# Order of the token stage and of the carry pass in a selective scan over images

**Trace summary.** How to read it: one execution, slowest core, us unless ns; L and a number is a source line. 1 busy time by engine, 2 the same in 40 slices (tenths; PEclk the granted TensorE clock), 3 DMA queues, 4 the chain that set the end, 5 groups by cost and what they waited for, 6 DMA issues and landing times.

```text
span 1435.7 us, 45893 instructions; the slowest of 8 cores (1430.2 to 1435.7 us)
## 1 busy us (share of the span) xinstructions
PE 1313.5 (91%) x19992; PEld 927.7 (65%) x19992; DVE 846.7 (59%) x1338; ACT 664.9 (46%) x1506; POOL 433.1 (30%) x665
## 2 busy tenths in 40 slices
PE   5899999998999998889989999999898999888897
PEld 5877863455557865557888778534555578554577
DVE  2512248949962369994453222598698524799654
ACT  2344314446654446654333443144466543566451
POOL 7000000006763126664220000000266540486541
PEclk9999999999999999989989999999999999899999
DMA  5000000001000010020010000000100000100001
GB/s 84 2 1 1 1 1 0 1 1 26 4 3 3 3 24 3 4 46 3 13 34 2 1 1 1 0 0 1 24 4 4 3 2 2 24 4 4 2 3 45
DMA packets 25734, 13.86 MB, mean 10 GB/s; under 512 B 24704, under 2 KB 25280, under 8 KB 25408
## 3 DMA queue, kind: packets, MB, share of 16 engines
q1 hardware_dynamic: 24336, 10.62, 3.7%
q10 hardware_dynamic: 1200, 0.30, 0.2%
HBM read 4.57 MB, written 3.15 MB: 5 GB/s over the span
## 4 chain that ended last, share of the span: by engine, by line
PE 77%; DVE 13%; issue 5%; ACT 2%; DMA 1%; DVEq 1%; ACTq 0%; SPq 0%; PEldq 0%
PE bank L905 9%; PE bank L666 7%; PE bank L654 7%; PE bank L888 5%; PE bank L848 5%; PE bank L813 5%; PE bank L714 4%; PE bank L834 4%; PE bank L740 4%; PE bank L752 4%; DVE arena L1378 4%; PE bank L786 4%; PE bank L634 3%; PE bank L527 3%; DVE r L1458 3%
## 5 line engine op out<-in xcount | busy, mean ns | idle before, releaser
L1206 POOL TENSOR_TENSOR arena<-wsuf,arena 128x96 f32<-128x96 f32 x256 | 125.1, 507 | 398.6 <-ACT wsuf L1082 398.6
L1458 DVE TENSOR_TENSOR r<-a,tri 128x768 f16<-128x768 f16 x256 | 212.4, 831 | 6.7 <-PE bank L813 6.7
L382 POOL TENSOR_TENSOR arena<-arena 128x384 f32<-128x384 f32 x128 | 148.9, 1163 | 132.3 <-ACT arena L1108 117.1
L1108 ACT ACTIVATE arena<-bank 128x384 f32<-128x384 f32 x256 | 126.0, 492 | 132.8 <-PE bank L813 132.3
L1206 POOL TENSOR_TENSOR arena<-ecum,arena 128x96 f32<-128x96 f32 x256 | 116.1, 476 | 126.5 <-PE bank L888 113.8
L813 PE MATMUL bank<-r,after 128*128 128x384 f16 x512 | 128.2, 333 | 27.5 <-DVE r L1458 25.9
L1507 DVE TENSOR_TENSOR arena<-arena,bank 96x512 f32<-96x512 f32 x64 | 63.8, 997 | 142.8 <-PE bank L905 142.8
L905 PE MATMUL bank<-arena 32*32 32x128 f32 x3072 | 139.6, 274 | 1.6 <-ACT arena L1139 1.6
L1043 ACT ACTIVATE arena<-arena 96x256 f32<-96x256 f32 x256 | 136.4, 534 | 2.6 <-DVEq L343 2.6
L1139 ACT ACTIVATE arena<-bank 96x512 f32<-96x512 f32 x128 | 75.6, 594 | 127.7 <-PE bank L888 127.7
L995 ACT ACTIVATE arena<-bank,bias 128x384 f32<-128x384 f32 x144 | 83.3, 581 | 107.6 <-PE bank L654 104.4
(11 more groups left out here) (166 smaller groups left out, 2090.3 us busy)
## 6 DMA issues: line engine op xcount, KB each, us to landing
arena<-dec SPq DMA_DIRECT2D x4, 780.0 KB, 7.3
arena<-in_x SPq DMA_DIRECT2D x2, 1536.0 KB, 12.9
out<-arena SPq DMA_DIRECT2D x8, 384.0 KB, 3.0
cst<-in_consts SPq DMA_DIRECT2D x1, 483.0 KB, 5.7
wbc<-in_wbc SPq DMA_DIRECT2D x1, 192.0 KB, 5.6
arena<-in_W2T ACTq DMA_DIRECT2D x1, 144.0 KB, 8.1
arena<-in_W ACTq DMA_DIRECT2D x1, 144.0 KB, 14.0
w1t<-in_W1T SPq DMA_DIRECT2D x1, 144.0 KB, 14.2
```

The costliest lines, as they stand in the source:

```text
L382: return eng.tensor_tensor(mk[:, c % WRING].rearrange("p (r t) -> p r t", r=R), ee[:, c % WRING].rearrange("p (r t) -> p r t", r=R), gm3[: ...
L1206: return tt(own_rows(c), rc(weight)[:, c, :].rearrange("p (g r) -> p g r", g=HALF).unsqueeze(3).broadcast_to((128, HALF, RH, N)), tok3[:, ...
L1458: v.tensor_tensor(r16[:, c % 2].rearrange("p k (t r) -> p k t r", r=R), a16[:, :, R * c:R * c + R].unsqueeze(2).broadcast_to((128, 2, Q, R ...
```

**Starting point.**

| what | value |
|---|---|
| time, three runs | 1442.59, 1493.52, 1440.85 us, median 1442.59 |
| profiled execution | 1437.59 us; span 1435.7 us |
| share of the span | PE 91%, PEld 65%, DVE 59%, ACT 46%, POOL 30% |
| chain that ended last | PE 77%, DVE 13%, issue 5%, ACT 2% |
| token stage of the rows, late part, 289.5 to 313.3 us | PE busy 23.76 of 23.80 us, clock 0.93 |
| softplus and sums behind it, 313.3 to 322.3 | PE 7.70, DVE 7.12 of 9.00 us, clock 0.81 |
| chunk loop, 322.3 to 415.0 | PE 83.68, DVE 85.67 of 92.70 us, clock 1.00 |
| carry pass of the rows, 433.0 to 485.0 | PE 51.05, ACT 23.77, POOL 18.26, DVE 11.96 of 52.00 us, clock 1.00 |
| token stage of the columns, 485.0 to 519.3 | PE 33.92 of 34.30 us, clock 1.00 |
| softplus and sums behind it, 519.3 to 529.0 | PE 8.10, DVE 6.96 of 9.70 us, clock 0.65 |

**Computes.**

```python
# layer 0: FFT upsampling, 96 -> 384 -> 96 with a quadratic in between, low pass; not touched here
# layer 1, for every image (L = 64*64 tokens, 192 channels, K = 4 directions of R = 6 heads, DH = 32, N = 16):
xi = silu(conv3x3_depthwise(x @ w_in) + b_conv)
xs = cross_scan(xi)                                # rows, columns, and both reversed
x_dbl = einsum('blkd,kcd->blkc', xs, x_proj_weight)
dts, Bs, Cs = x_dbl[..., :R], x_dbl[..., R:R+N], x_dbl[..., R+N:]
dt = softplus(dts + dtb)
decay = exp(dt * As)
h = decay * h + (dt * u) outer B                   # for each token in order
y = h . C + u * D
out = x + layernorm(cross_merge(y)) @ w_out
```

**Change tried.** In the row direction the first four blocks keep their order. Then the tokens of all later blocks are made at once, and behind them `bc` and `cb` of blocks 4 to 7 take turns without tokens between. In the column direction, where `bc` of the first four blocks was made earlier, all tokens come first. VectorE does the steps of softplus ahead of its copies in blocks 4 to 7, ScalarE its exponential and logarithm around `move_bc` of block 4, and TensorE the sums between `bc(6)` and `cb(6)`, into banks 2, 3, 6 and 7. The exponentials of the sums and the first two copies of u stand ahead of the barrier, and the filler matmuls `warm(WARM1, 3)` are gone. In the carry pass TensorE does `turn_c` of two pairs, then `carry` of the two pairs before.

```diff
--- before.py
+++ after.py
@@ -64,6 +64,7 @@
 WARM1, WARM0, WARM2 = 2, 5, 8
 LN_EXP = "natural_log_exp_and_others"
 NEXTBC = 4
+EARLY, SUMS = 4, 6
 SEEDS = 4
 NEXTG = 2
 WRING = 4
@@ -303,6 +304,7 @@
         dve_taps = sem("dve_taps")
 
         abs_ready, spe_ready, onep_ready, ln_ready = sem("abs_ready"), sem("spe_ready"), sem("onep_ready"), sem("ln_ready")
+        den_ready = sem("den_ready")
         aa_ready, cum_ready, cum_exp = sem("aa_ready"), sem("cum_ready"), sem("cum_exp")
         wsuf_ready = sem("wsuf_ready")
         fwd_scanned, bwd_scanned = sem("fwd_scanned"), sem("bwd_scanned")
@@ -724,13 +726,15 @@
                     def chunk_of_u(g, c):
                         return u4p[:, g, c, :] if o == 0 else u4p[:, g, :, c]
 
+                    def u_ready(b):
+
+                        pe.wait_ge(silu_done, img * 8 + min(3 + b - b % 2, 8))
+
                     def bc(o, b, bk=None):
                         n = o * (NC // CB) + b
                         bk = n % 2 if bk is None else bk
-                        if o == 0 and b % 2 == 0:
-
-
-                            pe.wait_ge(silu_done, img * 8 + min(3 + b, 8))
+                        if o == 0:
+                            u_ready(b)
                         if n >= 2 and bk == n % 2:
 
                             pe.wait_ge(b_moved, img * (2 * NC // CB) + (n - 1))
@@ -745,6 +749,8 @@
                         if n >= 2:
 
                             pe.wait_ge(tok_out, img * (2 * NC // TB) + (n - 1))
+                        if o == 0:
+                            u_ready(t)
 
                         for k in range(TB // 2):
                             for g in range(HALF):
@@ -767,13 +773,31 @@
                                        bct_of(o, b)[32 * d:32 * d + 32, 1, k * Q:(k + 1) * Q], start=True, stop=True, skip_group_check=True)
                         i.then_inc(g_ready, 1)
 
-                    for b in range(NC // CB):
-                        if o == 0 or b >= NEXTBC:
-                            bc(o, b)
-                        for t in range(CB // TB * b, CB // TB * (b + 1)):
-                            tokens(t)
-                        if o == 0 or b >= NEXTG:
+                    def sums():
+
+                        pe.wait_ge(aa_ready, img * 2 + (o + 1))
+                        mm(bank[7][:, 0:NC * R], K["after"], aa[:, :], start=True, stop=True).then_inc(cum_ready, 1)
+                        mm(bank[6][:, 0:NC * R], K["upto"], aa[:, :], start=True, stop=True)
+                        for h in range(R):
+                            for d in range(2):
+                                part = slice(Q * d, Q * d + Q)
+                                i = mm(bank[2 + d][0:C, 0:NC], headrow[part, h, :], rc(aa)[part, :, h], start=(h == 0), stop=(h == R - 1))
+                        i.then_inc(cum_ready, 1)
+
+                    for b in range(0 if o else EARLY):
+                        bc(o, b)
+                        tokens(b)
+                        cb(o, b)
+                    for t in range(0 if o else EARLY, NC // TB):
+                        tokens(t)
+                    if o == 1:
+                        for b in range(NEXTG, NEXTBC):
                             cb(o, b)
+                    for b in range(EARLY, NC // CB):
+                        bc(o, b)
+                        if b == SUMS:
+                            sums()
+                        cb(o, b)
                     ph.end()
 
 
@@ -789,16 +813,6 @@
 
                     for c in range(2):
                         turn_u(c)
-                    warm(WARM1, 3)
-
-                    pe.wait_ge(aa_ready, img * 2 + (o + 1))
-                    mm(bank[7][:, 0:NC * R], K["after"], aa[:, :], start=True, stop=True).then_inc(cum_ready, 1)
-                    mm(bank[6][:, 0:NC * R], K["upto"], aa[:, :], start=True, stop=True)
-                    for h in range(R):
-                        for d in range(2):
-                            part = slice(Q * d, Q * d + Q)
-                            i = mm(bank[4 + d][0:C, 0:NC], headrow[part, h, :], rc(aa)[part, :, h], start=(h == 0), stop=(h == R - 1))
-                    i.then_inc(cum_ready, 1)
 
                     def turn_u_later(c):
                         if c >= 2:
@@ -906,7 +920,13 @@
                                            start=(d == 0), stop=(d == 1), skip_group_check=True)
                         i.then_inc(carry_ready, 1)
 
-                    skewed([(0, turn_c), (-1, carry)], NP)
+                    def two_pairs(op):
+                        def both(k):
+                            for p in (2 * k, 2 * k + 1):
+                                op(p)
+                        return both
+
+                    skewed([(0, two_pairs(turn_c)), (-1, two_pairs(carry))], NP // 2)
                     ph.meet(wait=o == 0)
 
                 pe.wait_ge(carry_added, (img + 1) * 2 * NQ)
@@ -1054,40 +1074,48 @@
                         if c_too:
                             ac(by_chunk(0, bct_of(o, b)[0:64, 1]), by_chunk(o, bank[bk][64:128, :]), ACT.Copy).then_inc(c_moved, 1)
 
-                    for b in range(NC // CB):
-                        if o == 0 or b >= NEXTBC:
-                            move_bc(o, b, c_too=o == 0 and b < 2)
-                        for t in range(CB // TB * b, CB // TB * (b + 1)):
-                            tokens_out(t)
-                        if o == 0 and b == 0:
+                    def softplus_exp():
+
+                        act.wait_ge(abs_ready, img * 2 + (o + 1))
+                        ac(expn[:, :], expn[:, :], ACT.Exp, scale=-1.0).then_inc(spe_ready, 1)
+
+                    def softplus_ln():
+
+                        act.wait_ge(onep_ready, img * 2 + (o + 1))
+                        ac(dt[:, :], onep[:, :], ACT.Ln).then_inc(ln_ready, 1)
+
+                    def decays_of_sums():
+
+                        act.wait_ge(cum_ready, (img * 2 + o) * 2 + 1)
+                        ac(wsuf[:, :], bank[7][:, 0:NC * R], ACT.Exp).then_inc(wsuf_ready, 1)
+                        act.wait_ge(cum_ready, (img * 2 + o) * 2 + 2)
+                        ac(dec[0:C, 1:SLOT], bank[2][0:C, 0:NC], ACT.Exp)
+                        ac(dec[0:C, SLOT:SLOT + NC], bank[3][0:C, 0:NC], ACT.Exp)
+                        ac(ecum[:, :], bank[6][:, 0:NC * R], ACT.Exp).then_inc(cum_exp, 1)
+
+                    for b in range(0 if o else EARLY):
+                        move_bc(o, b, c_too=b < 2)
+                        tokens_out(b)
+                        if b == 0:
                             tanh(1, 2)
-                        if o == 0 and b == 1:
+                        if b == 1:
                             tanh(1, 3)
                             nc.scalar.preload_act_table_set(LN_EXP)
-                    ph.end()
-
+                    for t in range(0 if o else EARLY, NC // TB):
+                        tokens_out(t)
+                    softplus_exp()
+                    move_bc(o, EARLY, c_too=False)
+                    softplus_ln()
+                    for b in range(EARLY + 1, NC // CB):
+                        move_bc(o, b, c_too=False)
+                    decays_of_sums()
                     for c in range(2):
                         copy_u_twice(c)
+                    ph.end()
 
                     def copy_u_later(c):
                         if c >= 2:
                             copy_u_twice(c)
-
-
-                    act.wait_ge(abs_ready, img * 2 + (o + 1))
-                    ac(expn[:, :], expn[:, :], ACT.Exp, scale=-1.0).then_inc(spe_ready, 1)
-                    act.wait_ge(onep_ready, img * 2 + (o + 1))
-                    ac(dt[:, :], onep[:, :], ACT.Ln).then_inc(ln_ready, 1)
-                    act.wait_ge(cum_ready, (img * 2 + o) * 2 + 1)
-                    ac(wsuf[:, :], bank[7][:, 0:NC * R], ACT.Exp).then_inc(wsuf_ready, 1)
-
-                    def keep_sums(c):
-
-                        if c == 0:
-                            act.wait_ge(cum_ready, (img * 2 + o) * 2 + 2)
-                            ac(dec[0:C, 1:SLOT], bank[4][0:C, 0:NC], ACT.Exp)
-                            ac(dec[0:C, SLOT:SLOT + NC], bank[5][0:C, 0:NC], ACT.Exp)
-                            ac(ecum[:, :], bank[6][:, 0:NC * R], ACT.Exp).then_inc(cum_exp, 1)
 
 
                     def state_in(c):
@@ -1114,7 +1142,7 @@
                             act.wait_ge(inner_ready, n0 + (c + 1))
                             ac(y_chunks(o, q), y_bank(q), ACT.Copy).then_inc(inner_kept, 1)
 
-                    skewed([(2, copy_u_later), (0, decay), (0, keep_sums), (-3, state_in), (-5, keep_inner)])
+                    skewed([(2, copy_u_later), (0, decay), (-3, state_in), (-5, keep_inner)])
                     ph.end()
 
                     if o == 1:
@@ -1412,15 +1440,54 @@
                         v.tensor_tensor(gm3[:, CB * b:CB * (b + 1), :], bank[4 + n % 2][:, :].rearrange("p (c t) -> p c t", c=CB),
```

(65 more changed lines are left out.)

**Effect.** Change in run time: -1.5%.

The kernel after takes 1421.14 us (median; 1444.05 us for the kernel before, timed beside it): ratio 0.9847, 95% interval 0.9817 to 0.9877, about 22 us less. Of the four executions behind each median one was in a slow state, so the ratio is of fast ones alone. The forecast was 1427 us.

A forecast was written before the change was run, and what follows sets the result against it. The prediction took TensorE to bound the carry pass and late token stage. From 1442.6 us it took 18.6 for the carry pass, counted zero for the token stage and added 3 for clock losses: 1427 us, range 1415 to 1438.

The forecast's parts named there:

- forecast price of 0.29 us: Carry pass: two pairs of chunks done together save about 0.12 + 0.17 = 0.29 us of gaps between full and 32x32 tiles.
- The sum for the carry pass: Carry pass: 64 double pairs in four passes, each saving about 0.29 us, give 18.6 us.
- zero, plus or minus 1.5 us per direction: Token stage: up to 5.4 us per direction could vanish, about 5 to 6 us come back, net zero.
- the reasons given: Token stage: tokens no longer cover copies of B and C; waits and work behind the stage return about 5 to 6 us.
- forecast price of 0.85 us a wait: Token stage: G of blocks 4, 5 and 7 waits for a 0.69 us copy plus latency, about 0.85 us each.
- block 4 was put at about 2 us: Token stage, row direction: ScalarE's last token copy and softplus exponential ahead of B add about 1.2 us to the 0.85 wait.
- 1.4 + 0.9 us: After the last G: ScalarE's four exponentials and two u copies, about 1.4 us; barrier, first spread and decay matmul, another 0.9.
- 3 us for clock losses: Whole kernel: 3 us added for clock losses where filler matmuls went.
- The strongest way to a slower kernel: Token stages: short waits after block 4 halve the clock, doubling about 15 us a stage in all four: 1487 us.

**Why the time fell by 1.5%, and where the forecast held.**

**Main cause: half as many changes of tile shape in the carry pass.** With only the carry pass changed to two pairs at a time the kernel took 1419.05 us against 1440.38, which is the whole measured gain (the full change: 1421.14 against 1444.05). In that pass TensorE alternates between transposes on the full array (128 rows) and matmuls on 32x32 tiles. The trace shows the weight loads standing still for 0.17 us before each group of transposes and 0.18 us before each group of small tiles, and for nothing inside a group. A pair is 0.39 + 0.18 + 0.85 + 0.17 = 1.59 us; two together take 0.83 + 0.18 + 1.73 + 0.17 = 2.91. TensorE's matmuls filled 50.80 of 51.20 us of the pass, so the saving showed: 51.2 us became 46.1, four times. Busy times of the pass before (core 3: us, PE, PEld, DVE, ACT, POOL, clock, DMA share, GB/s):
```profile
433.10:484.30 51.20, 50.80 (x896) 39.90 (x896) 11.51 (x17) 23.77 (x40) 18.26 (x56) 1.00 0.01 3
```
The gaps at each change fit what the Trainium skill states in "TensorEngine Tiling (Array Packing)", section Key Properties: "Changing tiling mode (not just tile) drains the TensorE". The trace agrees as far as the weight loads stand still at each such change, for 0.17 or 0.18 us with the clock at 1.00.

**Two runs rule out waiting for data as the cause.** With the carry issued two pairs behind its turn, which gives the copy of C as much room, the kernel took 1438.19 us against 1440.38 and the period of a pair stayed 1.60 us. With the same instructions in groups of half the size, twice the changes, a pair took 1.89 us and the four carry passes 35 us more. The forecast price of 0.29 us for one pair's two changes held in either direction. What no run separates is the tile shape from the kind of work, as every change in this pass is also one between transposes and matmuls. In the chunk loop of the same trace, though, TensorE goes from transposes on 96x128 tiles to fp16 matmuls on 128x128 tiles. In 159 of 248 such changes on core 3 the second loads follow without a gap, so a change from transposes to matmuls needn't cost one; in the others they come later, many behind a wait for VectorE's operand `r`. One without a gap:
```profile
351.70 0.20 PEld L786 LDWEIGHTS bank<-cst,arena 96*128 96x128 f32 x2
351.84 0.18 PEld L813 LDWEIGHTS bank<-r,after 128*128 128x128 f16 x2
```

**The sum for the carry pass was 2 us short.** The forecast counted 64 double pairs at 0.29 us, 18.6 us; the passes lost 20.6. Most of the rest is the start: each pass had waited 0.40 us for its first copy. The run whose carry came two pairs behind took that wait away too (a pass took 50.5 us instead of 51.2).

**The token stage gives almost nothing, as forecast, and mostly for the reasons given.** The forecast was zero, plus or minus 1.5 us per direction. With the new token stage and the old carry pass the kernel took 1438.88 us against 1440.38, ratio 0.9984 (0.9965 to 1.0003). In the row direction the stretch from the first projection to the first decay matmul is 111.7 us after and 111.6 before. The 8.6 us that stood behind the stage fell to 1.9, and the stage grew from 103.0 to 109.7 us: about 3 us of it are the sums, which only moved, and 1.75, 0.83 and 0.89 us are TensorE waiting in blocks 4, 5 and 7 for the copies of B and C, which the tokens used to cover. The forecast price of 0.85 us a wait held; block 4 was put at about 2 us and came to 1.75. What stays behind the stage was put at 1.4 + 0.9 us and came to 1.7.

These lengths also depend on the granted clock. One stretch at the lower clock makes the row stage 3.3 or 3.4 us longer, before (99.6 or 103.0 us) and after (106.4 or 109.7), and most passes of either kernel have one. Over all eight cores and both images the mean from first projection to first decay matmul is 111.0 us before and 111.1 after in the rows, 44.2 and 42.6 in the columns. So the columns gained 1.6 us a pass, a little more than the forecast allowed.

**That these waits took the gain back was tested in part.** With the next block's projection issued ahead of each G, the waits for the copies vanished (12.0 us in all), and the row direction got 2.4 us shorter per image. The rest of the rows' 3.5 us went into a wait of 1.17 us for the log decays. The column direction got nothing: there VectorE, with its own share of y and softplus in front, delivers the log decays 2.3 us late for the sums. So the copies bound the rows, and VectorE stands right behind them, in the columns above all.

**The term that failed: 3 us for clock losses.** The forecast added them because the filler matmuls were gone and waits were new. The new token stage alone changed the time by -1.5 us, by the ratio's interval -5.0 to 0.4, which leaves no room for a kernel 3 us slower. As the stages by themselves give about 3 us less, a loss of a microsecond or two may still hide in it; no run shows it apart. The fillers had not kept the clock either: behind the column stage it had fallen to between 0.65 and 0.82 in 11 of 16 passes with them. The short stretch that is left there is where the columns gained: on cores 0 to 3 it had taken 8.7 to 10.2 us, and now takes 2.4 or 2.5. The clock did fall elsewhere, without a price: in the chunk loop of the rows it was 1.00 in all 16 passes before and is 0.98 or 0.99 in all 16 after, but VectorE paces that loop, which took 91.3 us on average before and 91.1 after. The granted clock of the profiled executions, averaged over the cores, is 0.977 before and 0.974 after.

The strongest way to a slower kernel in the forecast, half clock through the late token stage, did not happen. On the slowest core G of block 4 took 1.63 us for what takes 1.15 at full clock, and block 5's projection 3.11 for 1.98; the column stage had a clock of 1.00 in 15 of 16 passes.

Of the 22.9 us between the two medians the carry passes explain 20.6. The 1.5 us by which the token stage alone differed is not told from zero, and what is left, 0.8 us, is less than executions of one kernel differ. The forecast had 15.6 us: 2 us too little for the carry passes, 3 for a clock loss that did not show at that size, and nothing for the columns.

**What to carry to other kernels.**

Where TensorE alternates between full and small tiles and is busy throughout, count the changes, not only the matmuls: the gap before the first weight load of each group, read at a boundary and inside a group, prices a regrouping before it is made. Read it for the very shapes in question, as it differs between them (next section). Work placed between a projection and its consumer may be what hides the copy between them; before it is moved away, look for what will cover the copy instead. A serial stretch moved under a stage gives back only what the engines of that stage have free at that very point.

**What the runs showed that was not expected.**

The profile names GpSimd as what ended the gap before the transposes, in the kernel before 104 times for 18.0 us:
```profile
PEld bank L888 <- POOL arena L1206: 18.0, 104, 0.2
```
In the period looked at GpSimd had been done for 0.2 us (it ended at 451.36, the load began at 451.59), and the gap was just as long where the same profile named nothing. With gaps of one size to the hundredth, whatever engine is named, the releaser in this row is no cause. And the change of tiles cost the same after 2 transposes as after 8, and after 12 small loads as after 48.

The gap is not the same for other shapes. In the token stage of the kernel before (core 3) the weight loads go from 128x64 tiles to 32x64 tiles and on to 128x128 tiles:
```profile
302.52 1.12 PEld L752 LDWEIGHTS bank<-wtok,arena 128*64 128x64 f32 x32 [0.76 <-issue]
303.73 1.01 PEld L766 LDWEIGHTS bank<-arena 32*64 32x64 f32 x32
304.81 0.30 PEld L740 LDWEIGHTS bank<-arena,wbc 128*128 128x128 f32 x2
```
Here they stand still for 0.09 us before the small tiles and 0.07 us behind them, half of what the carry pass shows. The 0.76 us ahead of the 128x64 tiles are no such price: the matmuls of the projection before them were still running.
